# Decoder layer: attention and the layer's rest in one program per engine, with new orders of units

**Trace summary.** One profiled execution on the slowest core, in us unless ns is written; L12 is line 12 of the kernel. 1 busy time (PEld: TensorE's weight loads), 2 busy tenths in 40 slices (PEclk: granted clock), 3 DMA queues, 4 the chain that ended last, 5 costly groups with the idle time before them and its releaser, 6 DMA issues. The chain is left out here.

```text
span 425.0 us, 13080 instructions; the slowest of 8 cores (413.3 to 425.0 us)
## 1 busy us (share of the span) xinstructions
PE 384.8 (91%) x5157; PEld 285.3 (67%) x5157; DVE 294.8 (69%) x784; ACT 261.0 (61%) x573; POOL 102.0 (24%) x166
## 2 busy tenths in 40 slices
PE   6888898999899999999999899999976999999996
PEld 6674565666677765666666567766655865778896
DVE  4753678586687866779657567887314779989871
ACT  3467888686678876888657567864003159744630
POOL 4252222222322224223222223331003420022000
PEclk9897796599999999999769989999998899999999
DMA  7978989999999999989899997993892000000002
GB/s 193 288 255 218 306 285 268 324 310 337 285 320 304 317 237 336 298 269 277 256 290 296 271 286 240 302 318 90 245 329 75 2 0 2 3 2 0 2 25 75
DMA packets 44701, 90.67 MB, mean 213 GB/s; under 512 B 7968, under 2 KB 20384, under 8 KB 44384
## 3 DMA queue, kind: packets, MB, share of 16 engines
q1 hardware_dynamic: 34624, 57.58, 40.5%
q0 software_dynamic: 10016, 32.25, 28.4%
HBM read 49.96 MB, written 39.58 MB: 211 GB/s over the span
## 5 line engine op out<-in xcount | busy, mean ns | idle before, releaser
L716 DVE CUSTOM_DVE_ANT_0 bias<-ap_s,bias 128x512 f32<-128x512 f32 x128 | 87.9, 687 | 40.0 <-issue 37.3
L670 POOL DMA_DIRECT2D bias<-offset_scratch x128 | 69.0, 539 | 189.6 <-DMA offset_scratch<-offs 162.8
L816 ACT ACTIVATE bias<-bias,a_low 128x512 f32<-128x512 f32 x128 | 92.4, 722 | 32.4 <-DVE a_low L716 31.8
L734 DVE COPY probs_turned<-ap_t 128x512 f32<-128x512 f32 x128 | 87.9, 687 | 1.9 <-PE ap_t L892 1.8
L955 PEld LDWEIGHTS ap_rel<-probs_turned,rel_w 128*64 128x64 f32 x1792 | 64.8, 142 | 33.8 <-issue 24.9
L955 PE MATMUL ap_rel<-probs_turned,rel_w 128*64 128x64 f32 x1792 | 81.4, 234 | 3.0 <-DVE a_picked L755 1.1
L883 PE MATMUL ap_s<-k_st,q_st 64*128 64x512 f32 x128 | 68.6, 536 | 6.4 <-DVE a_low L716 6.2
L872 PE MATMUL ap_r<-table,q_st 64*128 64x320 f32 (+2 forms) x192 | 70.5, 422 | 4.3 <-ACT offs L797 1.6
L892 PEld LDWEIGHTS ap_t<-identity,bias 64*128 64x128 f32 x1024 | 58.2, 146 | 23.2 <-issue 20.7
L892 PE MATMUL ap_t<-identity,bias 64*128 64x64 f32 x1024 | 64.0, 237 | 6.5 <-DVE probs_turned L734 4.9
L799 ACT ACTIVATE offs<-ap_r 128x640 f32<-128x640 f32 x64 | 44.7, 699 | 24.4 <-PE ap_r L872 24.2
(11 more groups left out here) (184 smaller groups left out, 561.7 us busy)
## 6 DMA issues: line engine op xcount, KB each, us to landing
offset_scratch<-offs SPq DMA_DIRECT2D x192, 144.0 KB, 6.0
bias<-offset_scratch POOLq DMA_DIRECT2D x96, 256.0 KB, 6.8
offset_scratch<-offs SPq DMA_DIRECT2D x64, 112.0 KB, 4.7
bias<-offset_scratch POOLq DMA_DIRECT2D x32, 192.0 KB, 5.4
rel_w<-in_table_v SPq DMA_DIRECT2D x8, 640.0 KB, 15.3
q_st<-q_scratch SPq DMA_DIRECT2D x16, 128.0 KB, 7.5
k_st<-k_scratch SPq DMA_DIRECT2D x16, 128.0 KB, 6.5
w_raw<-in_w SPq DMA_DIRECT2D x2, 1024.0 KB, 12.0
```

Of the source, the lines that this page charges most:

```text
L670: pool.dma_start(bias[:, (STEPS * b + load) % BIAS_SLOTS, 0:moved(load // H)], bass.AP(offset_dram.tensor, offset_dram.offset + load % RD_ ...
L716: nc.vector.tensor_tensor_reduce(out=bias[:, place], in0=ps_s[:], in1=bias[:, place], scale=1.0, scalar=NEG, op0=ALU.add, op1=ALU.min, acc ...
L734: nc.vector.tensor_copy(probs_t[:, lb % 2, :, h].rearrange("p c (a l) -> p c a l", a=2), turned_halves.rearrange("p a c l -> p c a l")).th ...
L816: nc.scalar.activation(bias[:, place], bias[:, place], ACT.Exp, bias=low[:, place:place + 1], scale=-1.0, accum_out=sums[:, lb, h:h + 1]). ...
```

**Starting point.**

- time, median of 2 (lowest, highest): 430.11 us (426.56, 433.66)
- the profiled execution's own time: 427.09 us
- its span, slowest core (all cores): 425.0 us (413.3 to 425.0)
- PE, DVE, ACT, POOL busy: 384.8 (91%), 294.8 (69%), 261.0 (61%), 102.0 (24%) us
- mean granted TensorE clock, cores: 0.927 to 0.967
- attention's last TensorE work ends, OT0 starts: 323.2, 325.2 us
- the output projections' matmuls (L1399, Y1 and Y2), 64 in all: 16.4 us, mean 417 ns
- last instruction of the rest on VectorE: 422.3 us

**Computes.**

```python
def reference(x, ctx, mask, ...):        # x [16, 512, 256], ctx [16, 64, 256], f32
    x = x + attn(layernorm(x))           # 16 heads of 16, rel_k and rel_v added by distance r - l
    x = x + xattn(layernorm(x), ctx, ctx, mask)
    x = x + ffn(layernorm(x))            # ternary(W1), exact gelu, ternary(W2), FF = 1024
    return x
# attn:   softmax(Q K^T * scale + Q . rel_k[r-l]) (V + rel_v[r-l]) @ Wo.T + bo
# xattn:  softmax(where(mask == 0, -1e9, Q K^T / 4)) V @ wo + bias, 64 keys
# ternary(w) = clip(round(w / mean|w|), -1, 1)
```

**Modification.** The blocks of the attention and of the rest become one: each engine's program for the rest is appended to its program for the attention, so the meeting of the engines between them is gone. There is a way to put units of the rest into slots of the last attention pass (`ahead`), but its three tables are empty here: every unit stays behind the attention. The loads come in a new order, with batch 0's first and the feed-forward weights last. The orders of the units on TensorE, VectorE and ScalarE are new, and a unit may name its place in the ring (`@n`). The constant of the norm is made by VectorE, and ScalarE's early square root is dropped. GpSimd no longer waits for the end of the attention. To make room, `rows_n` takes the place of `rows_o`, `turned_o` and `rows_x` are split by batch, small tensors move into free ends of others, and a pad of 944 elements is added. The bodies of the rest's functions are otherwise only moved to the left, and are left out below.

```diff
         def start_last_loads(sp):
 
             rows = lambda ap: ap.rearrange("(t p) n -> p t n", p=P)
+
+            def load_rows(b):
+                whole_rows = slice(0, LBS if b < B - 1 else LBS - 2)
+                sp.dma_start(last.rows_o[:, b, whole_rows], rows(o_dram[b])[:, whole_rows]).then_inc(last.o_loaded[b], 16)
+
             sp.wait_ge(s_psum, B * STEPS)
-            for i in range(B):
-                sp.dma_start(last.residual[:, i], rows(io["x"][i])).then_inc(last.x_loaded[i], 16)
-
-            for dst, name in zip(last.w_raw, ("w1", "w2")):
-                sp.dma_start(dst, io[name].rearrange("p c n -> p (c n)")).then_inc(last.ffn_loaded, 16)
-
             for done in o_stored:
                 sp.wait_ge(done, 16 * (B * LBS // 2 - 1))
-            for b in range(B):
-                whole_rows = slice(0, LBS if b < B - 1 else LBS - 2)
-                sp.dma_start(last.rows_o[:, b, whole_rows], rows(o_dram[b])[:, whole_rows]).then_inc(last.o_loaded[b], 16)
-
+            load_rows(0)
             for done in r_written:
                 sp.wait_ge(done, WRITTEN * B * STEPS // IN_FLIGHT)
             sp.dma_start(last.wo_t, io["wo_attn"]).then_inc(last.wo_loaded, 16)
-            for dst, name in ((last.wk, "wk"), (last.wv, "wv")):
-                sp.dma_start(dst, io["cross_" + name]).then_inc(last.kv_loaded, 16)
+            sp.dma_start(last.residual[:, 0], rows(io["x"][0])).then_inc(last.x_loaded[0], 16)
             sp.dma_start(last.bias_parts, io["bias_parts"]).then_inc(last.bias_loaded, 16)
             sp.wait_ge(t_psum, B * STEPS)
             sp.dma_start(last.bias_rows.rearrange("p a n -> p (a n)"),
                          io["bias_rows"].rearrange("a n -> (a n)").partition_broadcast(P)).then_inc(last.bias_loaded, 16)
+            sp.dma_start(last.wq, io["cross_wq"]).then_inc(last.q_w_loaded, 16)
+            for dst, name in ((last.wk, "wk"), (last.wv, "wv")):
+                sp.dma_start(dst, io["cross_" + name]).then_inc(last.kv_loaded, 16)
             sp.dma_start(last.context_t, io["context"]).then_inc(last.kv_loaded, 16)
-            sp.dma_start(last.wq, io["cross_wq"]).then_inc(last.q_w_loaded, 16)
             sp.dma_start(last.mask.bitcast(I32), io["mask_t"]).then_inc(last.m_loaded, 16)
+            for b in range(1, B):
+                load_rows(b)
+                sp.dma_start(last.residual[:, b], rows(io["x"][b])).then_inc(last.x_loaded[b], 16)
+            for dst, name in zip(last.w_raw, ("w1", "w2")):
+                sp.dma_start(dst, io[name].rearrange("p c n -> p (c n)")).then_inc(last.ffn_loaded, 16)
 
...
+        rest = prepare_rest(nc, io, kept, last, out, stored, whole)
         block = ctx.enter_context(nc.Block())
...
         @block.scalar
         def _(act):
 
             nc.scalar.activation(warm[:], fold[:, 0:1], ACT.Exp)
+            rest_work = rest.scalar(act)
...
+            for step, i, part in behind(SCALAR_ORDER, SCALAR_AHEAD):
+                rest_work[step](i, part)
...
+            rest_unit = rest.tensor(pe)
+
+            def ahead(slot):
+
+                for unit in RING_AHEAD.get(slot, ()):
+                    if unit == OT_FIRST:
+                        pe.wait_ge(r_copied, B * STEPS)
+                    if unit == KV_FIRST:
+                        pe.wait_ge(rel_picked, B * STEPS // 4 - 1)
+                    rest_unit(unit)
...
+            for unit in behind(RING_ORDER, RING_AHEAD):
+                rest_unit(unit)
...
-RING_ORDER = order("""
-    OT0 KV0 OT1 Y1:0 Y1:1 KV1 XT0 Q0 XT1 S0.0 S0.1 S0.2 Q1 S0.3 PT0.0 PT0.1 S1.0 PT0.2 S1.1 PT0.3 S1.2 PS0 S1.3 PV0 IS0 PT1.0
-    PT1.1 SIZE0 Y2:0 PT1.2 PT1.3 PS1 PV1 IS1 X3T0 Y2:1 H0.0 H0.1 H0.2 H0.3 X3T1 H1.0 H1.1 H1.2 H1.3 Y3:0.0 Y3:0.1 Y3:1.0 Y3:1.1""")
-
-
+RING_TEXT = """
+    OT0@0 Y1:0@0 XT0@0 KV0@2 KV1@1 Q0@0 OT1@2 Y1:1@3 S0.0@1 S0.1@0 S0.2@2 XT1@3 S0.3 PT0.0 Q1 PT0.1 S1.0 PT0.2 S1.1 PT0.3 S1.2 PS0 S1.3 PV0 IS0 PT1.0
+    PT1.1 SIZE0 Y2:0 PT1.2 PT1.3 PS1 PV1 IS1 X3T0 Y2:1 H0.0 H0.1 H0.2 H0.3 X3T1 H1.0 H1.1 H1.2 H1.3 Y3:0.0 Y3:0.1 Y3:1.0 Y3:1.1"""
+RING_ORDER = order(RING_TEXT)
+
+
+def ring_slots():
+
+
+
+    slots, user, before = {}, {}, {}
+    for unit, item in zip(RING_ORDER, RING_TEXT.split()):
+        k = int(item.split("@")[1]) if "@" in item else min(range(RING), key=lambda k: RING_ORDER.index(user[k]))
+        slots[unit], before[unit], user[k] = k, user.get(k), unit
+    return slots, before
+
+
+RING_SLOT, RING_BEFORE = ring_slots()
+OT_FIRST, KV_FIRST = order("OT0")[0], order("KV0")[0]
+
+RING_AHEAD, VECTOR_AHEAD, SCALAR_AHEAD = {}, {}, {}
+
+
+def behind(units, ahead):
+
+
+    done = [unit for part in ahead.values() for unit in part]
+    return [unit for unit in units if unit not in done]
 
 
 VECTOR_ORDER = order("""
-    BLOCKS0 SCALE0 KV0 UNSEEN0 X1SUM0 X1STATS0 X1NORM0 X1SUM1 X1STATS1 KV1 X1NORM1 MAX0.0 SHIFT0.0 MAX0.1 SHIFT0.1 MAX0.2 SHIFT0.2
+    EPS0 BLOCKS0 SCALE0 X1SUM0 X1STATS0 X1NORM0 UNSEEN0 KV0 KV1 X1SUM1 X1STATS1 MAX0.0 SHIFT0.0 X1NORM1 MAX0.1 SHIFT0.1 MAX0.2 SHIFT0.2
     MAX0.3 SHIFT0.3 MAX1.0 SHIFT1.0 MAX1.1 SHIFT1.1 MAX1.2 RECIP0 SHIFT1.2 MAX1.3 SHIFT1.3 DIVIDE0 EDGE0 TERN0.0 X2SUM0 X2STATS0
     RECIP1 X2NORM0 DIVIDE1 LO0 TERN0.1 X2SUM1 X2STATS1 GHI0.0 GHI0.1 X2NORM1 GLO0.0 GLO0.1 LO1 GHI0.2 GLO0.2 GHI0.3 GLO0.3 GHI1.0
     GLO1.0 GHI1.1 GLO1.1 GHI1.2 GLO1.2 GHI1.3 GLO1.3 RESULT0.0 RESULT0.1 RESULT1.0 RESULT1.1""")
 
 SCALAR_ORDER = order("""
-    OT0 OT1 DEV1:0 XT0 DEV1:1 Q0 XT1 SIZE0 EXP0.0 EXP0.1 Q1 EXP0.2 PT0.0 PT0.1 EXP0.3 PT0.2 PT0.3 EXP1.0 EXP1.1 EXP1.2 PV0 EXP1.3
+    OT0 DEV1:0 XT0 Q0 OT1 DEV1:1 EXP0.0 EXP0.1 XT1 SIZE0 EXP0.2 Q1 PT0.0 PT0.1 EXP0.3 PT0.2 PT0.3 EXP1.0 EXP1.1 EXP1.2 PV0 EXP1.3
     PT1.0 PT1.1 PT1.2 PT1.3 DEV2:0 PV1 HI0 GELU0.0 GELU0.1 DEV2:1 HI1 GELU0.2 GELU0.3 GELU1.0 GELU1.1 GELU1.2 GELU1.3""")
...
+class Rest:
...
+    def __init__(self, sync, gpsimd, vector, scalar, tensor):
+        self.sync, self.gpsimd, self.vector, self.scalar, self.tensor = sync, gpsimd, vector, scalar, tensor
...
-def rest_phase(nc, io, kept, last, out, stored):
+def prepare_rest(nc, io, kept, last, out, stored, ctx):
...
-        block = ctx.enter_context(nc.Block())
...
-        @block.gpsimd
-        def _(pool):
-            pool.wait_ge(last.attended, B * LBS)
-            nc.gpsimd.memset(ones, 1.0).then_inc(const_ready, 1)
-            nc.gpsimd.memset(eps[:], EPS).then_inc(const_ready, 1)
+    def gpsimd(pool):
+        nc.gpsimd.memset(ones, 1.0).then_inc(const_ready, 1)
...
+        def make_eps(i, part):
+            nc.vector.memset(eps, EPS).then_inc(eps_ready, 1)
...
-            act.wait_ge(const_ready, 2)
-            nc.scalar.activation(warm[:], eps[:], ACT.Sqrt)
...
+                act.wait_ge(eps_ready, 1)
...
-            for n, (unit, i, part) in enumerate(RING_ORDER):
-                if n >= RING:
...
-                    before, its_item, its_part = RING_ORDER[n - RING]
-                    pe.wait_ge(TAKEN[before], 3 if before == "SIZE" else nth(before, its_item, its_part))
-                WORK[unit](n % RING, i, part).then_inc(filled[unit], 1)
+        def fill(unit):
+            work, i, part = unit
+            if RING_BEFORE[unit]:
...
+                before, its_item, its_part = RING_BEFORE[unit]
+                pe.wait_ge(TAKEN[before], 3 if before == "SIZE" else nth(before, its_item, its_part))
+            WORK[work](RING_SLOT[unit], i, part).then_inc(filled[work], 1)
+        return fill
...
+    return Rest(sync, gpsimd, vector, scalar, tensor)
...
-        rest_phase(nc, io, kept, last, out, stored)
```

More of the change, by code:

```diff
@@ L138, with __init__ @@
 class Shared:
-    def __init__(self, nc, ctx):
-        sb = lambda name, shape, dt=F32: ctx.enter_context(nc.sbuf_tensor(name, shape, dt))
+    def __init__(self, nc, ctx, memory):
+        sb = lambda name, shape, dt=F32: memory.enter_context(nc.sbuf_tensor(name, shape, dt))
         self.group_mask = sb("group_mask", [P, TILES, TILE])
@@ L462, in filled_at, with attention_phase @@
     return (None, None) if n is None else (n, FILL[n])
-def attention_phase(nc, io, kept, turned, turned_place, shared, whole, q_dram, k_dram, o_dram, offset_dram):
+def attention_phase(nc, io, kept, turned, turned_place, shared, memory, whole, out, stored, q_dram, k_dram, o_dram, offset_dram):
     with ExitStack() as ctx:
-        sb = lambda name, shape, dt=F32: ctx.enter_context(nc.sbuf_tensor("a_" + name, shape, dt))
-        ps = lambda name, shape: ctx.enter_context(nc.psum_tensor("ap_" + name, shape, F32))
+        sb = lambda name, shape, dt=F32: memory.enter_context(nc.sbuf_tensor("a_" + name, shape, dt))
+        ps = lambda name, shape: memory.enter_context(nc.psum_tensor("ap_" + name, shape, F32))
         sem = lambda name: ctx.enter_context(nc.semaphore("a_" + name))
@@ L512, in attention_phase @@
         last = Last(nc, whole, kept)
-        last.attended = o_ready
+        memory.close()
+        rest = prepare_rest(nc, io, kept, last, out, stored, whole)
```

(139 more changed lines are left out.)

714 lines of the change are left out of this document (375 added, 339 removed).

**After the run.** The edit cost 4.0% of the run time.

The changed kernel takes 449.29 us (median of 11 runs; before 432.02 us, median of 10); the ratio to before is 1.0401, 95% interval 1.0317 to 1.0485.

The account below looks back on a forecast made before the run. After the seam, the order of units on the chain TensorE shares with VectorE and ScalarE was taken to count: +7 (seam's 2 us deducted), +7 and +1 gave +15, less about 3 absorbed, +12: 442 us, range 434 to 449.

Parts of the forecast that it names:

- forecast +12: Whole kernel: a sum of +15 us, of which later pauses were expected to absorb about 3.
- clock term: Just after the seam, where the clock was 0.67: new idle time may lower it again, +1 us.
- The seam: Between attention and rest: TensorE's 1.96 us wait at the barrier before the first transposes goes, about 2 us gained.
- The first cost: Up to the first maximum: TensorE stands still about 6.5 us for batch 0's norm; +7 us, the seam's 2 taken off.
- The forecast of the end point: First maximum of the scores: near 356 us, counted from the first transposes at 323.2.
- the base: Time of the first maximum in the kernel before, 348.87 us, against which 356 gave +7.
- The second cost: Behind the first maximum: ScalarE's sums and other work delay Q1's copy, VectorE waits about 5 us, X1NORM1 moved too; +7 us.
- Absorption: Later pauses in the kernel were expected to absorb about 3 us of the +15 us sum.

**Why the direction was right and the size fell short.**

The forecast was 442 us, from 434 to 449, that is 12 us more than the 430.11 us known for the kernel before; 449.29 us came, 17.3 us more than the 432.02 us that the kernel before takes as measured beside it. That the kernel becomes slower because TensorE's order no longer covers the norm was right. Of the 7.3 us between 442 and 449.29, 1.9 are the time of the kernel before, which the forecast had from two executions. The rest, 5.3 us over the forecast +12, lies in steps of the sum: the 3 us that later pauses were to absorb, where 0.5 us came on top instead (3.5), and the cost of the uncovered norm with its clock term, forecast 8 us and measured 9.4 (1.4); the cost of batch 1's late scores was off by 0.1, and 0.3 are in none of the measured stretches.

**The main cause.** The new orders of the units, with their ring places, are the whole loss, 18.2 us (449.29 to 431.10): with the orders of before in the same single block, the kernel took 431.10 us (0.9984 of before, 0.9933 to 1.0034). The units up to batch 0's queries make the larger part: with these alone put back it took 437.78 us. In the old order batch 0's keys and values ran on TensorE during the copy of the first transposes, and batch 1's projection and its keys and values during batch 0's norm. In the new one all of these come behind the norm, and TensorE stands still for 1.21 us before the first projection, for 6.63 us in the norm, of which 1.28 us are the table load, and for another 1.72 us before batch 1's projection. The new order has nothing of its own to put into these pauses: the tables of units that go ahead into the attention are empty.

**The seam.** Forecast 2 us gained, and they are: the first transposes of the rest follow the attention's last matmuls at once, where TensorE had waited 1.96 us. But with the old orders in one block nothing that can be measured was left of them (431.10 us for 432.02), above all since the square root's table load (1.28 us) now stands in the chain of the norm; that the load would do so was forecast too. The Trainium skill, "ScalarE: Activation LUTs", section "What ACT_TABLE_LOAD costs", gives about 1283 ns for one; the trace has 1.28 us.

**The first cost and the clock.** For the norm of batch 0 that nothing covers any more, +7 us were forecast with the seam taken off, and +1 for a lower clock. Together they were +9.4: from the first transposes of the rest to the first maximum of the cross-attention scores 33.3 us for 21.9, less the seam's 2. The forecast of the end point was good, 32.8 us behind the first transposes (356 less 323.2); the step that failed here is the base. It was taken from one core of before, which needed 23.7 us since its clock was low behind the seam, where the median core needed 21.9: 1.8 us. The clock's part was also mis-sized. It was forecast as 1 us and was 2.7: behind the pause the granted clock was 0.59 and the transposes, keys and values took 7.1 us; with the pause filled by transposes that no one reads they took 4.4 us at a clock of 1.00, and the median stretch fell from 33.3 to 30.9 us. The forecast of the end point allowed some 2 us for a slow first projection instead; it took its full-clock 3.69 us on five of eight cores and 5.1 to 5.6 us on three.

**The second cost, forecast +7.** This was batch 1's late scores. Its size was right (27.1 us for 20.05 from the first maximum to the first division of the cross attention) and its mechanism was wrong, so the size was partly luck. The forecast had ScalarE's sums of the weights hold back the copy of batch 1's queries, which was to end some 15 us after the first maximum. It ended 15.5 us after it, but it had waited 1.01 us for TensorE, and with the sums moved away the stretch stayed at 27.1 us (the kernel took 450.20 us) and VectorE's wait for batch 1's scores at 5.79 us, for 5.76. The sums are the next in line: the copy would have come at most 1.01 us sooner. What holds it, as the trace reads, is TensorE's matmuls of the queries: they need batch 1's norm, now behind the first maximum, and a place in the ring of results that is free when VectorE has subtracted the maxima of the third tile of scores (366.14; the queries start at 366.18 on core 5), and then run at a low clock (5.40 us for 3.70). With only the later units put back to their old order (batch 1's norm and transposes ahead of the first maximum, its queries sooner), this wait is gone (19.8 us to the division). But the first maximum comes 7.0 us later, so that alone this brings only 449.29 to 446.56 us, which is within the noise.

**Absorption, forecast -3.** Pauses later in the kernel were to absorb 3 us of the loss. There was none of this: nothing behind the first division got shorter, it got 0.5 us longer (53.2 us for 52.7, in every kernel with the single block). Of this, 0.1 to 0.3 us lie in the last 128 matmuls, which took 15.05 us from the first start to the last, for 14.73 on five cores of before and 14.99 on three; the cause stays open. The terms as measured, 9.4, 7.1 and 0.5, sum to 17.0 us, against 17.3 us in the times. This is the largest step that failed: no row of the kernel before showed a later pause that could absorb anything, and leaving it out would have given 445 us.

**What to carry to other kernels.**

When units are reordered on an engine that works in order, ask of each wait what ran during it before and what will now; the sum of those pauses, each with the slow stretch that TensorE's clock adds behind it, is the price. An order made for one place of the work can cost more than it brings when the units stay in another. Take the base of a stretch from several cores, not from the slowest one, and do not subtract for later slack that no row shows.

**What the runs showed of the hardware that was not expected.**

TensorE's pause of 6.6 us cost 2.7 us more in the 7.1 us of work behind it, and 40 transposes that no one reads took that away (4.4 us at a clock of 1.00) without touching the pause. But filling a pause did not always keep the clock. Ahead of batch 1's second transposes TensorE pauses again, for 3.8 us; in the changed kernel the clock was 1.00 in this pause and in the 4.7 us behind it, with 2.51 us of work, and fell only in the full work of batch 1's queries (0.68, 5.40 us for 3.70). With 26 transposes in the pause, and then 2.45 us of work in 4.7 us, the queries still ran at 0.70 on the slowest core and took over 5.1 us on six of eight cores. Whether the pause or the thin work behind it brings the low clock on is not separated by these runs.
